# Rebuilding the ramp of layer 0 in a two-layer cross-attention and feed-forward kernel

**Profiler page.** How to read it: one execution, slowest core, us unless ns; L and a number is a source line. 1 busy time by engine, 2 the same in 40 slices (tenths; PEclk the granted TensorE clock), 3 DMA queues, 4 the chain that set the end, 5 groups by cost and what they waited for, 6 DMA issues and landing times.

```text
span 494.6 us, 9502 instructions
## 1 busy us (share of the span) xinstructions
PE 372.1 (75%) x3025; PEld 239.3 (48%) x3025; DVE 377.6 (76%) x1212; ACT 256.6 (52%) x518; POOL 160.3 (32%) x352
## 2 busy tenths in 40 slices
PE   0238899999998547999904789999999861992547
PEld 0112466666665344988901236666665430430247
DVE  7699999999983454574445999999999453799882
ACT  1110477776778217333401057777777841589950
POOL 0832244445643267400055143454531111000000
PEclk9999999999999858999965569999999995996959
DMA  8156333233312012136223211221220000000002
GB/s 222 46 145 238 110 103 99 76 104 89 103 56 63 0 49 71 52 125 226 58 74 86 64 44 52 68 72 36 65 68 4 3 2 0 0 1 0 0 2 85
DMA packets 54175, 34.14 MB, mean 69 GB/s; under 512 B 4950, under 2 KB 51030, under 8 KB 54126
## 3 DMA queue, kind: packets, MB, share of 16 engines
q1 hardware_dynamic: 48862, 29.47, 20.3%
q10 hardware_dynamic: 4240, 1.97, 1.6%
q0 software_dynamic: 1024, 2.10, 1.4%
HBM read 16.26 MB, written 10.49 MB: 54 GB/s over the span
## 4 chain that ended last, share of the span: by engine, by line
PE 49%; DVE 21%; issue 12%; ACT 6%; DMA 5%; POOL 5%; SPq 2%; ACTq 1%; POOLq 0%; DVEq 0%
PE ps L762 11%; PE ps L729 8%; PE ps L749 7%; DVE mx L647 7%; PE ps L1002 3%; PE ps L993 3%; PE ps L1242 3%; DMA qstack<-mt 3%; PE ps L1226 2%; DVE am L1132 2%; PE ps L799 2%; PE ps L825 1%; PE ps L787 1%; DMA ys_d<-on 1%; DVE kstack L1150 1%
## 5 line engine op out<-in xcount | busy, mean ns | idle before, releaser
L647 DVE TENSOR_REDUCE mx<-ps 128x2 f32<-128x512 f32 x256 | 172.5, 682 | 9.2 <-PE ps L749 8.9
L518 ACT ACTIVATE ex<-ps 128x512 f32<-128x512 f32 x256 | 137.7, 603 | 24.2 <-PE ps L729 22.9
L749 PE MATMUL ps<-kstack,qstack 122*128 122x256 bf16 x512 | 95.4, 301 | 13.4 <-DVE mx L647 8.9
L729 PE MATMUL ps<-qstack,kstack 128*128 128x256 bf16 x512 | 79.9, 277 | 4.8 <-ACT ex L518 3.2
L762 PE MATMUL ps<-ex,vpad 128*32 128x256 f32 x1024 | 68.5, 385 | 0.1
L749 PEld LDWEIGHTS ps<-kstack,qstack 122*128 122x128 bf16 x512 | 45.2, 102 | 46.2 <-DVE mx L647 34.3
L729 PEld LDWEIGHTS ps<-qstack,kstack 128*128 128x128 bf16 x512 | 46.1, 99 | 23.5 <-ACT ex L518 11.9
L762 PEld LDWEIGHTS ps<-ex,vpad 128*32 128x32 f32 x1024 | 26.7, 109 | 24.8 <-issue 11.1
L486 POOL DMA_INDIRECT ctxt<-ys_d,gslot x16 | 15.7, 981 | 49.8 <-DMA ys_d<-on 46.0
L1215 PE MATMUL ps<-c,w3t 128*128 128x512 f32 x48 | 23.5, 648 | 10.4 <-ACT w L1107 10.3
L493 POOL TENSOR_SCALAR xn<-x,nw,nmr 128x128 f32<-128x128 f32 x32 | 14.2, 451 | 50.4 <-DVE nmr L609 43.1
(11 more groups left out here) (191 smaller groups left out, 637.9 us busy)
## 6 DMA issues: line engine op xcount, KB each, us to landing
kstack<-kd SPq DMA_DIRECT2D x32, 192.0 KB, 3.0
qstack<-qparts SPq DMA_DIRECT2D x96, 64.0 KB, 2.6
w<-in_L_ffn_W SPq DMA_DIRECT2D x16, 256.0 KB, 3.0
kd<-c SPq DMA_DIRECT2D x6, 512.0 KB, 2.7
kd<-c SPq DMA_DIRECT2D x6, 384.0 KB, 3.6
ot<-xs_d SPq DMA_DIRECT2D x23, 64.0 KB, 1.8
ys_d<-on SPq DMA_DIRECT2D x23, 64.0 KB, 1.5
ctxt<-in_ctx SPq DMA_DIRECT2D x4, 256.0 KB, 6.3
```

Source lines behind the costliest of these rows:

```text
L518: C.activation(ex[:, n % 4, r, :, :], st_bank[u % 3][:, :].rearrange("p (k q) -> p k q", k=2), ACT.Exp, scale=ISQ).then_inc(sm("exp_done"), 1)
L647: V.reduce_max(mx[:, n % 2, :, r, p], a_bank[u % 3][:, :].rearrange("q (t k) -> q t k", t=2), AX.X).then_inc(sm("red_done"), 1)
L729: last = T.matmul(st_bank[u % 3][:, S * t:S * t + S], kstack[:, b % RING, r, s, P * t:P * t + P], qstack[:, b % RING, s, :], start=(t == 0 ...
L749: last = T.matmul(a_bank[u % 3][:, S * t:S * t + S], qstack[0:MROW, n % RING, p, P * t:P * t + P], kstack[0:MROW, n % RING, r, p, :], star ...
```

**Timings so far.**

| | before |
|---|---|
| median of 3 runs | 496.35 us (496.18 to 496.38) |
| profiled execution | 496.3 us, span 494.6 us |
| busy PE, DVE, ACT, POOL | 75%, 76%, 52%, 32% |
| PE busy from 0 to 38 us | 6.96 us |
| DVE, POOL busy from 7 to 21 us | 10.70, 8.34 us |
| ScalarE copy of 128x256 from PSUM | 0.37 us |
| a cast of L236 at 28.89 us, 128x512 | 0.43 us |
| VectorE's filling of `neg` (L331) | 1.76 us |

**Reference program.**

```python
x = x + _L0_xattn_ref(_layernorm(x), ctx, ctx, w_out, b_out)   # then the experts, then layer 1

def _L0_xattn_ref(q, k, v, w_out, b_out):
    qh, kh, vh = (split(q), split(k), split(v))      # 16 heads of 8
    scores = jnp.einsum('bhqd,bhkd->bhqk', qh, kh) * scale
    weights = jax.nn.softmax(scores, axis=-1)
    out = jnp.einsum('bhqk,bhkd->bhqd', weights, vh)
    return out.transpose(0, 2, 1, 3).reshape(B, S, E) @ w_out.T + b_out
```

**Patch.** Seven things change together.

- The identity comes from VectorE: a running count along the row is compared with the row's own number, which four 32x32 transposes of the count give. VectorE also makes the other constants. GpSimd makes none with affine_select or iota.
- x and context are loaded in pieces of 2, 2 and 12 tiles. Most weights are loaded later, by SyncE.
- The keys are turned in five pieces (2, 2, 4, 4, 4 tiles). ScalarE copies a part to bf16, TensorE subtracts it from the bank with the negative identity, and ScalarE copies the next part. VectorE has no part in it. The first three queries of each layer are split in the same way.
- Batch 0's keys go from `kp` straight into `kstack`, by twelve stores on two queues, six of them issued by ScalarE; for this its tokens are permuted so that the partitions of both sides match. They no longer go through DRAM. Batch 1's and the others' keys still do, the others' with a store that waits for all fifteen parts.
- VectorE normalises batches 0 and 1, GpSimd the rest.
- Zeroing is split by ring slot: GpSimd fills slot 0 first, slots 1 and 2 in the middle of the ramp, and ScalarE slot 3 at step (-1, 2).
- The rows of -1 are filled later and stored in two halves.

The diff, cut to its core (waits on counts that only follow from it and the weight list are left out):

```diff
+PIECES = ((0, 2), (2, 4), (4, 8), (8, 12), (12, 16))
+piece_bank = (ps[0], ps[1], ps[2], ps[6], ps[0])
+def piece_of(b):
+    return b if b < 2 else b // 2 + 1
...
+def keys0_turn_pe(pe, j):
+    a, z = PIECES[j]
+    pe.wait_ge(sm("cperm"), z)
+    if j == 4:
+        pe.wait_ge(sm("k_part"), 3)
+    for t in range(a, z):
+        last = T.matmul(piece_bank[j][:, P * (t - a):P * (t - a) + P], xn[:, t, :], ident[:, :],
+                        start=(t == a), stop=(t == z - 1), skip_group_check=True)
+    last.then_inc(sm("p_k", 0), 1)
+def keys0_less_pe(pe, j, c):
+    cols, n = piece_tokens(j)
+    pe.wait_ge(sm("k_part"), 3 * j + c + 1)
+    T.matmul(piece_bank[j][:, 0:n], nidentb[:, :], kp[:, c, cols], start=False, stop=True, skip_group_check=True).then_inc(sm("k_less"), 1)
+def keys0_part_act(act, j, c):
+    cols, n = piece_tokens(j)
+    if c == 0:
+        act.wait_ge(sm("p_k", 0), j + 1)
+    else:
+        act.wait_ge(sm("k_less"), 2 * j + c)
+    C.copy(kp[:, c, cols], piece_bank[j][:, 0:n]).then_inc(sm("k_part"), 1)
...
 def keys0_pe(pe):
     pe.wait_ge(sm("ident"), 1)
-    keys0_chunks_pe(pe, (0, 1))
-def keys0_chunks_pe(pe, chunks):
...
+def late_piece(b, s):
+    g = 8 * b + s + 13
+    return (2 + g // 2, g % 2) if 0 <= g <= 6 else None
...
-def keys0_dve(dve, c):
-    L, col = 0, slice(512 * c, 512 * c + 512)
-    dve.wait_ge(sm("a_k", L), c + 1)
-    link(dve, V.tensor_tensor(kr[:, col], ps[c][:, :], kp[:, 0, col], ALU.subtract), "dve_chain")
-    link(dve, V.tensor_copy(kp[:, 1, col], kr[:, col]), "dve_chain")
-    V.tensor_tensor(kp[:, 2, col], kr[:, col], kp[:, 1, col], ALU.subtract).then_inc(sm("d_k", L), 1)
...
 def prologue_sp(sp):
-    for i in range(4):
-        sp.dma_start(ctxt[:, 4 * i:4 * i + 4, :], c_v[:, 4 * i:4 * i + 4, :]).then_inc(sm("ld_ctx", i), 16)
-    sp.wait_ge(sm("neg"), 1)
-    sp.wait_ge(sm("kzero"), 4)
+    for i, (a, z) in enumerate(((0, 2), (2, 4), (4, 16))):
...
+    for c in range(3):
+        sp.wait_ge(sm("k_part"), c + 1)
+        direct_keys(sp, 0, c)
+        if c == 0:
+            direct_keys(sp, 1, c)
+def direct_keys(eng, r, c):
+    for i in range(SLOTS):
+        if K_SLOT[i] == c:
+            eng.dma_start(kstack[SROW * i + r:SROW * i + SROW:2, 0, r, :, :], kp[DK * PAIRS * r:DK * PAIRS * (r + 1), c, 0:S]).then_inc(sm("k_first"), 16)
+def second_keys_sp(sp):
+    for i in range(SLOTS):
+        sp.wait_ge(sm("k_part"), 3 + K_SLOT[i] + 1)
+        keys_slot_sp(sp, 0, i, slice(S, 2 * S), "kd_second")
...
-    for n in range(2):
-        for i in range(SLOTS):
-            keys_slot_sp(sp, 0, i, slice(S * n, S * n + S), ("kd_first", "kd_second")[n])
-def first_keys_sp(sp):
-    sp.wait_ge(sm("kd_first", 0), 16 * SLOTS)
-    for r in range(2):
-        sp.dma_start(kstack[r:SROWS:2, 0, r, :, :], kd[0][r:SROWS:2, :, 0:S]).then_inc(sm("k_first"), 16)
+        sp.dma_start(kstack[k:k + 3, 2 * half:2 * half + 2, r, :, :].rearrange("k a p t -> k a (p t)"), neg[0:6, :]).then_inc(sm("neg_stored", half), 16)
...
 def prologue_act(act):
-    act.dma_start(x[:, 0:4, :], x_v[:, 0:4, :]).then_inc(sm("ld_x", 0), 16)
-    act.dma_start(x[:, 4:16, :], x_v[:, 4:16, :]).then_inc(sm("ld_x", 1), 16)
-    with nc.allow_non_contiguous_dma(reason="two vectors of 128 elements"):
-        for i, n in enumerate(("b_q", "b_k")):
-            act.dma_start(bqk[:, i:i + 1], A[n].unsqueeze(1)).then_inc(sm("ld_w"), 16)
-    for dst, n in ((wq, "w_q"), (wk, "w_k"), (wv, "L1_xattn_W_V"), (wo[0], "w_out_t"), (wo[1], "L1_xattn_W_O"), (wr, "L0_ffn_Wr")):
-        act.dma_start(dst[:, :], A[n]).then_inc(sm("ld_w"), 16)
-    for dst, n in ((bo[0], "L0_xattn_b_out"), (bo[1], "L1_xattn_b_O"), (bv, "L1_xattn_b_V")):
-        act.dma_start(dst[:, :], A[n].partition_broadcast(P)).then_inc(sm("ld_w"), 16)
-    act.dma_start(w3[:, 2 * FF:3 * FF], A["L1_ffn_w_down"]).then_inc(sm("ld_w"), 16)
-    keys0_chunks_act(act, (0, 1))
...
+    cperm_act(act, range(0, 2))
+    act.wait_ge(sm("ident"), 1)
+    C.activation(nidentb[:, :], ident[:, :], ACT.Copy, scale=-1.0).then_inc(sm("ident"), 1)
+    act.dma_start(x[:, 4:16, :], x_v[:, 4:16, :]).then_inc(sm("ld_x", 2), 16)
+    for c in range(3):
+        keys0_part_act(act, 0, c)
+    act.wait_ge(sm("kzero"), 1)
+    for c in (1, 2):
+        act.wait_ge(sm("k_part"), c + 1)
+        direct_keys(act, 1, c)
+    cperm_act(act, range(2, 4))
...
 def prologue_pool(pool):
-    G.memset(ident[:, :], 0.0).then_inc(sm("pool_chain"), 1)
-    chains["pool_chain"] = 1
-    pool.wait_ge(sm("pool_chain"), 1)
-    G.affine_select(out=ident[:, :], in_=ident[:, :], compare_op=ALU.not_equal, fill=1.0, base=0,
-                    pattern=[[-1, P]], channel_multiplier=1).then_inc(sm("ident"), 1)
-    for i in (2, 3):
...
-    G.iota(epri[:, :], [[-1, E8]], base=E8, channel_multiplier=0, allow_small_or_imprecise_dtypes=True).then_inc(sm("consts"), 1)
-    G.iota(tidx[:, :], [[1, MT]], base=0, channel_multiplier=0, allow_small_or_imprecise_dtypes=True).then_inc(sm("consts"), 1)
-    pool.wait_ge(sm("ident"), 1)
-    G.tensor_copy(identb[:, :], ident[:, :]).then_inc(sm("consts"), 1)
-    pool.wait_ge(sm("consts"), 6)
-    G.affine_select(out=before[:, :], in_=ones[:, :], compare_op=ALU.is_gt, fill=0.0, base=0, pattern=[[1, P]],
-                    channel_multiplier=-1).then_inc(sm("consts"), 1)
+def prologue_pool_mid(pool):
+    pool.wait_ge(sm("ln_step"), 2 * LN_LEN + 5)
+    G.memset(kslot(1), 0.0).then_inc(sm("kzero"), 1)
+    G.memset(qslot(1), 0.0).then_inc(sm("qzero"), 1)
+    prologue_pool_late(pool)
+    G.memset(kslot(2), 0.0).then_inc(sm("kzero"), 1)
+    G.memset(qslot(2), 0.0).then_inc(sm("qzero"), 1)
...
+def zero_slot_act(act, i):
+    act.wait_ge(sm("zt"), 1)
+    for ap in (kslot(i), qslot(i)):
+        k = ap.shape[1] // D
+        C.copy(ap.rearrange("p (k d) -> p k d", d=D), zt[:, :].unsqueeze(1).to_broadcast([P, k, D])).then_inc(sm("zeroed"), 1)
...
 def prologue_dve(dve):
-    V.memset(neg, -1.0).then_inc(sm("neg"), 1)
-    for i in (0, 1):
-        V.memset(kst_f[:, 2048 * i:2048 * i + 2048], 0.0).then_inc(sm("kzero"), 1)
-    cperm_dve(dve, range(8))
+    def dl(ins):
+        link(dve, ins, "dve_chain")
+    dl(V.memset(ones[:, :], 1.0))
+    dl(V.tensor_tensor_scan(count[:, :], ones[:, :], ones[:, :], -1.0, ALU.add, ALU.mult))
+    for k in range(P // BLK):
+        rows = slice(BLK * k, BLK * k + BLK)
+        last = V.transpose(row_of[rows, :], count[rows, rows])
+    dl(last)
+    V.tensor_tensor(ident[:, :], count[:, :], row_of[:, 0:1].to_broadcast([P, P]), ALU.is_equal).then_inc(sm("ident"), 1)
...
+def cperm_act(act, tiles):
+    for t in tiles:
+        if t in (0, 2, 4):
+            act.wait_ge(sm("ld_ctx", t // 2), 16)
+        dst, src = (as_perm_k(xn[:, t, :]), perm_k(ctxt[:, t, :])) if t < 2 else (as_perm(xn[:, t, :]), perm(ctxt[:, t, :]))
+        C.copy(dst, src).then_inc(sm("cperm"), 1)
...
+def query_slot(eng, n, i):
+    k = SROW * i
+    eng.dma_start(qstack[k:k + SROW, n % RING, :, :], qparts[:, n % 2, Q_SLOT[i], :]).then_inc(sm("q_loaded", n % RING), 16)
...
     for b, s in steps:
-        if L == 0 and (b, s) == (-3, 0):
-            first_keys_sp(sp)
+        if L == 0 and (b, s) == (-3, 2):
+            second_keys_sp(sp)
+        if L == 0 and (b, s) == (-3, 2):
+            weights_sp(sp, 0, 2)
+        if L == 0 and (b, s) == (-2, 2):
+            neg_sp(sp, 0)
+        if L == 0 and (b, s) == (-1, 2):
+            neg_sp(sp, 1)
+        if L == 0 and s == 4 and b in (0, 1, 2):
+            weights_sp(sp, 3 * b + 2, 3 * b + 5)
         n = b + 3 if b < 0 else b + 2
         if s == 0 and ok(n) and (b < 0 or n >= 3) and (L == 1 or b >= -2):
...
+                if L == 0 and n < 3:
+                    sp.wait_ge(sm("kzero"), n + 1)
+                if L == 0 and n == 3:
+                    sp.wait_ge(sm("zeroed"), 1)
                 for r in range(2):
                     sp.dma_start(kstack[r:SROWS:2, n % RING, r, :, :], kd[L][r:SROWS:2, :, S * n:S * n + S]).then_inc(sm(f"k_loaded{L}", n % RING), 16)
...
+                pool.wait_ge(*upto("ln_step", L, LN_LEN * (b - LNB)))
+            for i in range(2 if L == 1 or n >= 2 else 0):
                 t = 2 * n + i
                 dst = xn[:, t, :]
                 last = G.tensor_scalar(as_perm(dst) if L == 0 else dst, perm(x[:, t, :]) if L == 0 else x[:, t, :],
                                        nw[:, k, 1, i:i + 1], nmr[:, k, i:i + 1], ALU.mult, ALU.add)
-            last.then_inc(sm("xn_ready"), 1)
+            if L == 1 or n >= 2:
+                last.then_inc(sm("xn_ready"), 1)
             pool.wait_ge(*upto("xn_ready", L, n + 1))
             if L == 0 and n == 0:
-                pool.wait_ge(sm("ld_w"), 16 * 12)
+                pool.wait_ge(sm("ld_bo"), 16)
             G.tensor_tensor(x[:, 2 * n:2 * n + 2, :], x[:, 2 * n:2 * n + 2, :],
                             bo[L][:, :].unsqueeze(1).to_broadcast([P, 2, D]), ALU.add).then_inc(sm("bias_added"), 1)
...
```

(185 more changed lines are left out.)

78 lines of the change are left out of this document (50 added, 28 removed).

**Forecast.** A serial ramp bounds the kernel up to the first row maximum, then VectorE, then TensorE. 496.3 - 18 (ramp) + 3 (given back) = 481.3, stated as 482.0 us, range 477.5 to 487.5.

**After the run.** Change in run time: -2.5%.

| | before | after |
|---|---|---|
| median | 496.37 us (same chip) | 484.19 us (483.83 to 485.3) |
| ratio | | 0.9754, 95% interval 0.9711 to 0.9797 |
| span of the profiled execution | 494.6 us | 481.9 us |
| first row maximum starts | 37.53 us | 21.11 us |
| first transposed scores start | 53.62 us | 43.11 us |

A forecast was written before the change was run, and what follows sets the result against it.

The forecast's parts named there:

- What bounds the kernel there: Up to the first row maximum: a serial ramp, keys unturned until GpSimd's identity at 12.9 us, first maximum at 37.5 us.
- The ramp becomes 18 us shorter: Layer 0's start: identity at about 3 us, keys turned at 5, first row maximum at about 19 us, 18 us off.
- The 5.07 us cast: Key path before the change: VectorE's 512-column cast takes 5.07 us beside GpSimd's zeroing, like casts later 0.43.
- 3 us are given back on SyncE's queue: Behind the first maximum: last key stores wait for fifteen parts, their reload precedes the maxima's store; about 3 us lost.
- Layer 1 changes by under 1 us: Layer 1 as a whole: its time was to change by under 1 us.
- The sum: Whole kernel: 496.3 - 18 + 3 = 481.3 us, stated as 482.0 because such chains slip.
- The way to a slower time: Batches 1 to 3: SyncE's queue and ScalarE's added work lose all 18 us, about 498 us; slower given 0.02.

**Why the change gained 12 us, and which terms of the forecast were off.**

The main cause of the measured outcome is that the serial ramp of layer 0 lost two waits for GpSimd, whose first operation that is no memset starts late in every run: x of batch 0 is normalised at 7.17 us instead of 21.37. That is 14.2 of the 16.4 us by which the first row maximum came earlier; the way from there to the maximum became 2.2 us shorter (16.2 to 13.9). With the identity alone given back to GpSimd the changed kernel took 9.4 us more; with the normalising of the first two batches alone given back, 5.7 us more. The two stand one behind the other: an early identity put alone into the kernel before moved GpSimd's normalising by 3.6 us (21.37 to 17.76), the first maximum by the same 3.6 us, and the time by 4.9. So both moves are needed, and the two prices can't be added or told apart by one undoing. That the two alone would be enough isn't shown. No run put just this pair into the kernel before, where VectorE, which still split the keys and queries, was busy for 12.8 of the 13.6 us ahead of the first maximum; how much the work taken off it adds stays open.

**What bounds the kernel there (right in kind, not in the links).** The forecast said that up to the first row maximum the kernel is a serial ramp, started by the identity at 12.9 us, and went on by the keys: their turn, a slow cast, their stores and their reload. A serial ramp with a late identity at its head it was, and the first maximum came 16.4 us earlier (37.53 to 21.11). But the link behind the identity was GpSimd's zeroing and its normalising at 21.37 us, and then VectorE's list. The forecast doesn't name GpSimd's normalising, the second of the two waits, though the change took it away.

**The ramp becomes 18 us shorter (right in kind, 1.6 us too much).** The forecast had the key and query stores landed by about 16 us and named VectorE's own work (layernorms, copies, the filling of `neg`) as what comes last, for a first maximum at 19 us. Keys were turned at 4.46 us, as foreseen. But the last wait was the chain between ScalarE and TensorE, which the sum left out. One link of it, a copy of 128x256 and the matmul that subtracts it, takes 0.86 us from copy to copy (copies start at 11.12, 11.98 and 12.84 us), and with the turning of keys and queries between, the chain ended at 20.6 us. VectorE was close behind: it had waited 2.1 us for the second turn of keys, and idled only 0.54 us for the first scores. In the chain stand the three key stores that ScalarE issues itself, 2.92 us; what they cost alone isn't shown. With batch 0's keys through DRAM, as before, ScalarE's first query part came 2.0 us earlier, but SyncE then issued the queries' stores 3.9 us later, and the first maximum stayed at 21.14 us. So on balance the new way of these keys was no part of the shorter ramp.

**The 5.07 us cast (right as a wait, but not what the first maximum waited for).** The forecast put this time down to GpSimd's zeroing beside it. In the kernel before with the early identity, where GpSimd was idle, the same cast took 0.43 us. The key stores then began and the first scores came 5.7 us earlier, yet the first maximum moved by only 3.6 us, as much as GpSimd's normalising did. By the Trainium skill, page "SBUF — State Buffer", section "Who interferes with whom", a VectorE cast in a two-port mode and a GpSimd instruction exclude each other for the length of an instruction, and the second to issue blocks. The traces agree on the blocking but not on its length: in the kernel before the cast began at 15.42 us, inside a filling of `kstack` that ended at 16.38, and ended only at 20.49, behind the fillings of `qstack` (16.32 to 19.86 us) and the small ones after them. It waited through several of GpSimd's instructions, not one.

**3 us are given back on SyncE's queue (right in mechanism, half of what was given back).** The forecast named the last key stores and the reload ahead of the maxima's store. From the first maximum to the first transposed scores it took 22.0 us, 5.9 more than before, in two parts. The queue took 3.5 us, close to the forecast: the maxima were ready at 36.96 us and their store was issued at 40.49. With only the order on the queue changed it was issued at 36.58 us, the scores started 3.9 us earlier and the span fell by 4.2 us. The other 2.4 us were missing from the sum: the time from the first maximum to the transposing grew from 12.6 to 15.0 us. Half of it, 1.3 us, lies up to the last maximum of batch 0: VectorE waited for scores, 0.79 and 0.33 us, as TensorE now turns and subtracts key pieces between them and waits for ScalarE's copies. The other 1.1 us lie behind it. GpSimd had the maxima's parts ready at 34.95 us, and TensorE, whose list had the split of the third query and eight matmuls of scores first, turned them at 36.14 (before: 0.05 us behind GpSimd). So the splitting that was moved to TensorE and ScalarE holds up this part of the ramp, as the trace has it; no run tried it alone.

**Layer 1 changes by under 1 us (wrong).** The forecast gave no reason for this term and left it out of its sum. It missed the order of VectorE's program: the split stood ahead of combining and normalising the next batch, so that VectorE idled 2.5 us for the query first. Layer 1's ramp gained 2.2 us (52.48 to 50.30 us from the last expert tile to the second batch's maxima), and with layer 1's split alone put back on VectorE it was 52.66 us again; the whole time of that run, 2.5 us longer, has an interval that overlaps the changed kernel's.

**The sum.** Forecast were -18 + 3 with nothing for layer 1, and 482.0 us with an allowance. Measured marks: -16.4, +5.9, then -0.3 in the rest of layer 0's attention and in the experts, -2.2 in layer 1's ramp, and +0.3 behind it, which makes -12.7 us of span; the time fell by 12.2 us, to 484.19 us. The ramp's gain and what was given back were both misjudged to the good side, by 4.5 us together. That the time ended as near as 2.2 us to the forecast is in part luck, as layer 1, which the forecast had at nothing, paid back 2.2; without that the time would have been some 486.4 us, by estimate, still inside the range.

**The way to a slower time** (SyncE's queue and ScalarE's added work eat the ramp's gain) was real, with the 5.9 us given back, but small: once the first transposed scores run, TensorE's pace sets the rest, and from batch 1's maxima to batch 7's it took 83.7 us against 84.2.

**What to carry to other kernels.**

In a serial ramp look for what each engine can start at all, not only for what it costs: an operation of 0.3 us on an engine that isn't ready yet was worth 9.4 us, and moving only the first of two such waits gained 3.6 us of the ramp's 16.4, as the second still stood. A slow instruction isn't the bound for being slow: taking 4.6 us off a cast moved the first scores by 5.7 us, but the first maximum waited for another chain. After a ramp is shortened, read the queue of the engine that issues transfers in its program's order: one store that was ready stood 3.5 us behind a reload and two other stores that could go elsewhere, and putting it ahead of the reload gained 4.2 us of span. An engine that waits in the middle of its list delays all that stands behind it, so a split of 1.2 us taken off VectorE gained 2.2 us where the wait in front of it was 2.5.

**What the runs showed of the hardware that was not expected.**

GpSimd ran memsets from 0.7 us on, but its first operation of another kind began late in every kernel: at 12.59 us before, at 13.07 with the identity given back to it, at 15.21 with the normalising given back, and at 16.89 in the kernel before with the early identity. It came 11.6, 9.3, 11.6 and 8.5 us behind the last memset, and the profile names no releaser ("issue"). In the changed kernel the first such operation, the adding of the bias, had its normalised x at 7.9 us and its bias at about 10.0 (the load was issued at 1.79 us and landed 8.2 us later), and began at 15.03. In the kernel before with the early identity, the later ones follow each other closely. What fills the pause isn't shown by any trace here.

TensorE's granted clock: after, it was 0.50 from 34 to 36 us and again from 42 to 46, behind an idle stretch from 38.7 to 43.1 us (0.50 is 1.2 GHz and 1.00 is 2.4 GHz), where the kernel before had 1.00 in the same part of its work. Yet from the first transposed scores to the first products with the values it took 5.8 us at that clock and 5.7 before, so in this stretch no more than 0.1 us of cost shows.
